# The second attention: probabilities turned by the DMA engines instead of TensorE

**Profile.** The page is one execution under the profiler, slowest core; times in us unless marked ns, Lnnn a source line. Parts: engine busy times, 40 slices in busy tenths (PEclk is TensorE's granted clock), DMA queues, the critical chain, the costliest instruction groups (busy, mean ns, idle before and its releaser), DMA issues. The chain is left out here.

```text
span 2021.6 us, 32040 instructions
## 1 busy us (share of the span) xinstructions
PE 1747.7 (86%) x11311; PEld 1057.6 (52%) x11311; DVE 1204.0 (60%) x2486; ACT 992.3 (49%) x1933; POOL 139.1 (7%) x174
## 2 busy tenths in 40 slices
PE   4999999999999985899982889888888888889993
PEld 1555545455555544744541556555555555556772
DVE  4555563646545446267776888878787887541112
ACT  1434343333434345224440888878787887621220
POOL 0000000000000000000000111111111111011003
PEclk8999999999999997899995999999999999989997
DMA  9000000000000005011105000000000000097983
GB/s 291 26 0 19 4 15 13 5 19 0 19 4 15 5 0 203 1 32 32 33 12 191 8 2 2 2 2 1 2 1 2 2 1 2 2 297 247 331 286 123
DMA packets 50177, 113.74 MB, mean 56 GB/s; under 512 B 5442, under 2 KB 11502, under 8 KB 50062
## 3 DMA queue, kind: packets, MB, share of 16 engines
q1 hardware_dynamic: 45774, 98.21, 14.8%
q0 software_dynamic: 4288, 13.90, 2.0%
HBM read 90.86 MB, written 21.23 MB: 55 GB/s over the span
## 5 line engine op out<-in xcount | busy, mean ns | idle before, releaser
L1468 DVE TENSOR_REDUCE d_mx<-d_pS 128x1 f32<-128x1024 f32 (+1 forms) x300 | 346.5, 1155 | 73.5 <-PE d_pS L1165 66.5
L1165 PE MATMUL d_pS<-K3T,d_Q3T 96*128 96x512 bf16 (+1 forms) x1152 | 316.4, 386 | 72.3 <-DVE d_mx L1468 35.0
L1354 ACT ACTIVATE d_E<-d_pS,d_nm 128x1024 int16<-128x1024 f32 (+1 forms) x300 | 349.3, 1165 | 1.5 <-PE d_pS L1165 1.5
L1362 ACT COPY d_IT<-d_pT 128x512 f32<-128x512 f32 (+1 forms) x300 | 170.4, 568 | 107.4 <-PE d_pT L1209 100.0
L351 ACT ACTIVATE a_P<-a_pS,a_nm,a_qscale 100x461 f32<-100x461 f32 x128 | 94.2, 737 | 230.3 <-DVE a_nm L458 230.2
L1209 PEld LDWEIGHTS d_pT<-identb,d_I 128*128 128x128 bf16 x2300 | 160.2, 101 | 78.8 <-issue 20.4
L1209 PE MATMUL d_pT<-identb,d_I 128*128 128x128 bf16 x2300 | 185.9, 225 | 1.6 <-DVE d_I L1485 1.0
L1165 PEld LDWEIGHTS d_pS<-K3T,d_Q3T 96*128 96x128 bf16 x1152 | 86.7, 100 | 184.5 <-DVE d_mx L1468 88.1
L456 DVE TENSOR_REDUCE a_mx<-a_pS 100x1 f32<-100x461 f32 x128 | 81.1, 634 | 104.2 <-PE a_pS L255 100.9
L1311 POOL CAST d_I<-d_E 128x840 bf16<-128x840 int16 x100 | 90.1, 901 | 569.7 <-ACT d_E L1354 569.7
L223 PE MATMUL a_pR<-a_wq,a_xnT 128*100 128x512 f32 x256 | 121.8, 621 | 5.4 <-DVE a_qr L409 4.7
(11 more groups left out here) (309 smaller groups left out, 2656.7 us busy)
## 6 DMA issues: line engine op xcount, KB each, us to landing
e_w<-in_w SPq DMA_DIRECT2D x28, 704.0 KB, 8.9
e_w<-in_w SPq DMA_DIRECT2D x28, 512.0 KB, 10.2
xslot<-d_zero SPq DMA_DIRECT2D x28, 256.0 KB, 7.8
e_got<-xslot SPq DMA_DIRECT2D x28, 256.0 KB, 5.7
yslot<-e_y POOLq DMA_DIRECT2D x28, 256.0 KB, 7.1
a_kr<-in_ctxT SPq DMA_DIRECT2D x8, 722.0 KB, 4.0
scratch<-in_ctxF SPq DMA_DIRECT2D x11, 512.0 KB, 3.7
e_w<-in_w SPq DMA_DIRECT2D x28, 192.0 KB, 13.0
```

What stands on the lines that cost most here:

```text
L1165: mm = nc.tensor.matmul(out[:, a:a + n], Q3T[:, i, :], K3T[:, i, key + a:key + a + n], start=True, stop=True)
L1354: nc.scalar.activation(E[:, i % 2, key:key + keys], pE[s][:, 0:keys], ACT.Exp, bias=nm[:, i % 2, 0:1], scale=nm[:, i % 2, 1:2], accum_out= ...
L1362: nc.scalar.copy(IT[:, i % 2, G * g:G * g + n, :].rearrange("p r t -> p (r t)").bitcast(F32), pT[bank][:, 0:n * 64]).then_inc(t_free[bank], 1)
L1468: nc.vector.tensor_reduce(mx[:, first + s:first + s + 1], pM[s][:, 0:PIECE[s][1]], AX, ALU.max)\
```

**Starting point.**

| what | value |
|---|---|
| median of 3 runs (lowest to highest) | 2020.25 us (2019.85 to 2023.99) |
| the profiled execution, its span | 2023.4 us, 2021.6 us |
| PE busy over the span | 1747.7 us (86%) |
| DVE busy | 1204.0 us (60%) |
| ACT busy | 992.3 us (49%) |
| POOL busy | 139.1 us (7%) |
| DMA | 113.74 MB moved, mean 56 GB/s |

**Reference program.**

```python
def _fq_sym(x, axis):                       # forward value only
    s = max(|x|, axis) / 127;  s = max(s, 1e-8)
    return clip(round(x / s), -127, 127) * s

def _fq_unsigned(x, axis):
    s = max(x, axis) / 255;  s = max(s, 1e-8)
    return clip(round(x / s), 0, 255) * s

def _L1_xattn_ref(x, cond, Wq, bq, Wkv, bkv, Wp, bp):
    q = (x @ Wq + bq).reshape(1, B * N, H, hd)            # 800 queries, H = 16, hd = 32
    kv = (cond @ Wkv + bkv).reshape(1, -1, 2, H, hd)      # 2888 keys, all batches together
    k, v = kv[:, :, 0], kv[:, :, 1]
    q = _fq_sym(transpose(q * hd ** -0.5), axis=-1)
    k = _fq_sym(transpose(k), axis=-1)
    v = _fq_sym(transpose(v), axis=2)
    attn = softmax(einsum('bhqd,bhkd->bhqk', q, k))
    attn = _fq_unsigned(attn, axis=-1)
    out = einsum('bhqk,bhkd->bhqd', attn, v)
    return transpose(out).reshape(B, N, C) @ Wp + bp
```

**Change tried.** All three pieces of a unit are now converted to bf16 by POOL. SP issues two transposing transfers for each unit, one for the first 16 blocks of 128 keys and one for the last 7, from I straight to IT, which has three buffers instead of two. PE no longer turns the probabilities and ACT no longer copies them. The outputs of all heads of a tile gather side by side in one PSUM bank (pV), from which DVE scales them directly, so that ACT's copy to O falls away; the other bank (pX) serves the smaller work of a tile. The values of a unit are multiplied three units after its scores. ACT takes its scale directly from qstep, which now has two buffers, as den has. The tiles are no longer a loop: every unit is written out on every engine.

```diff
@@ the queues and buffers
-        G = 8
-        GROUPS = [range(G * g, min(G * (g + 1), NK)) for g in range(3)]
+    CUT = 16
+    NU = H1 * LAST + PACK
+    LAG, NIT = 3, 3
-        qnew, qstep, nqstep = sb("qnew", [128, H1]), sb("qstep", [128, H1]), sb("nqstep", [128, H1])
+        qstep, nqstep = sb("qstep", [128, 2, H1]), sb("nqstep", [128, 2, H1])
-        IT = sb("IT", [128, 2, NK, 128], BF16)
-        O, On, OT, y = sb("O", [128, D]), sb("On", [128, D]), sb("OT", [128, KC, 128]), sb("y", [128, D])
+        IT = sb("IT", [128, NIT, NK, 128], BF16)
+        On, OT, y = sb("On", [128, D]), sb("OT", [128, KC, 128]), sb("y", [128, D])
-        pT = [ps(f"pT{i}", [128, 512]) for i in range(2)]
+        pV, pX = ps("pV", [128, 512]), ps("pX", [128, 512])

@@ sync
+            sp.wait_ge(pad_ready, 1)
+            for u in range(NU):
+                b = u % NIT
+                if u >= NIT:
+                    sp.wait_ge(v_full, u - NIT + 1)
+                sp.wait_ge(rounded, PARTS * u + 2)
+                sp.dma_start_transpose(IT[:, b, 0:CUT, :], I[:, u % 2, 0:128 * CUT]).then_inc(it_in[b], 16)
+                sp.wait_ge(rounded, PARTS * u + 3)
+                sp.dma_start_transpose(IT[:, b, CUT:NK, :], I[:, u % 2, 128 * CUT:128 * NK]).then_inc(it_in[b], 16)
+                if u == H1 * LAST - 5:
...

@@ tensor
-            def turn_probs(at, base, t, i, g):
-                u = unit(t, i)
-                if g < 2:
-                    pe.wait_ge(dve_rounded, 4 + 2 * u + g + 1)
-                else:
-                    pe.wait_ge(pool_rounded, 2 + u + 1)
-                bank = take(at, base, ("t", i, g))
-                out = pT[bank][:].bitcast(BF16)
-                for r, ch in enumerate(GROUPS[g]):
-                    mm = nc.tensor.transpose(out[:, r * 128:(r + 1) * 128], I[:, i % 2, 128 * ch:128 * (ch + 1)], identb[:])
-                mm.then_inc(t_full[bank], 1)
...
+            def values(u):
+                t, i, packed = spot(u)
+                pe.wait_ge(it_in[u % NIT], 32 * (u // NIT + 1))
+                if i == 0 and t:
+                    pe.wait_ge(O_ready, t)
                 for ch in range(NK):
                     n = KROWS[ch]
                     if packed:
...
-                        out, rhs = pT[bank][:, 0:D1], V[0:n, ch, h * D1:(h + 1) * D1]
-                    mm = nc.tensor.matmul(out, IT[0:n, i % 2, ch, :], rhs, start=(ch == 0), stop=(ch == NK - 1))
-                mm.then_inc(t_full[bank], 1)
+                        out, rhs = pV[:, i * D1:(i + 1) * D1], V[0:n, ch, i * D1:(i + 1) * D1]
+                    mm = nc.tensor.matmul(out, IT[0:n, u % NIT, ch, :], rhs, start=(ch == 0), stop=(ch == NK - 1))
+                mm.then_inc(v_full, 1)
...
-            tile(0, first=True)
-            with pe.Fori(1, LAST - 1) as t:
-                tile(t)
-            tile(LAST - 1, after_packed=True)
-            tile(LAST, packed=True)
+            for u in range(NU + LAG):
+                for s in range(PARTS):
+                    if u + 1 < NU:
+                        scores_max(u + 1, s)
+                    if u < NU:
+                        scores_exp(u, s)
+                    if s == 0:
+                        if u >= LAG:
+                            values(u - LAG)
+                    else:
+                        extra_work(extra(u), s - 1)

@@ gpsimd
-            for u in range(H1 * LAST + PACK):
-                pool.wait_ge(e_done[2], 2 + u + 1)
-                nc.gpsimd.tensor_copy(I[:, u % 2, key:key + keys], E[:, u % 2, key:key + keys]).then_inc(pool_rounded, 1)
+            for u in range(NU):
+                for s in range(PARTS):
+                    key, keys = PIECE[s]
+                    if s == 0 and u >= 2:
+
+                        pool.wait_ge(it_in[(u - 2) % NIT], 32 * ((u - 2) // NIT + 1))
+                    pool.wait_ge(e_done[s], u + 1)
+                    nc.gpsimd.tensor_copy(I[:, u % 2, key:key + keys], E[:, u % 2, key:key + keys]).then_inc(rounded, 1)

@@ scalar
-                nc.scalar.activation(E[:, i % 2, key:key + keys], pE[s][:, 0:keys], ACT.Exp,
-                                     bias=nm[:, i % 2, 0:1], scale=nm[:, i % 2, 1:2],
-                                     accum_out=den[:, i, s:s + 1]).then_inc(e_done[s], 1)
-            def copy_probs(at, base, i, g):
-                bank = full(act, at, base, ("t", i, g))
-                n = len(GROUPS[g])
-                nc.scalar.copy(IT[:, i % 2, G * g:G * g + n, :].rearrange("p r t -> p (r t)").bitcast(F32),
-                               pT[bank][:, 0:n * 64]).then_inc(t_free[bank], 1)
-            def outputs(at, base, t, i, first, packed):
...
-                    nc.scalar.copy(O[:, h * D1:(h + 1) * D1], pT[bank][:, 0:D1]).then_inc(t_free[bank], 1)
...
+                nc.scalar.activation(E[:, u % 2, key:key + keys], pE[s][:, 0:keys], ACT.Exp, bias=nm[:, u % 2:u % 2 + 1],
+                                     scale=qpack[:, i:i + 1] if packed else qstep[:, t % 2, i:i + 1],
+                                     accum_out=den[:, t % 2, i, s:s + 1]).then_inc(e_done[s], 1)

@@ vector
-                nc.vector.tensor_copy(nm[:, i % 2, 1:2], qstep[:, i:i + 1])
...
-            def rounds(t, i, s):
-                key, keys = PIECE[s]
-                dve.wait_ge(e_done[s], 2 + unit(t, i) + 1)
-                nc.vector.tensor_copy(I[:, i % 2, key:key + keys], E[:, i % 2, key:key + keys]).then_inc(dve_rounded, 1)
...
+                dve.wait_ge(v_full, H1 * t + n)
+                if t < LAST:
+                    per_head = lambda t_: t_[:].rearrange("p (h d) -> p h d", d=D1)
+                    nc.vector.tensor_tensor(per_head(On), per_head(pV), rden[:].to_broadcast([128, H1, D1]), ALU.mult)\
+                        .then_inc(O_ready, 1)
+                    return
```

More of the change, by code:

```diff
@@ L1041, in layer1_attention @@
[L1041 to L1046, removed]
-            if packed:
[L1048 to L1052, removed]
@@ L1057, in order @@
[L1057 to L1067, removed]
@@ L1069, in places @@
[L1069 to L1089, removed]
+        nm_ready, pad_ready, rounded = sem("nm_ready"), sem("pad_s"), sem("rounded")
+        it_in = [sem(f"it_in{i}") for i in range(NIT)]
+        v_full, O_ready, OT_ready = sem("v_full"), sem("O_ready"), sem("OT_s")
+        x_full, x_free = sem("x_full"), sem("x_free")
+        block = ctx.enter_context(nc.Block())
@@ new lines, in spot, with extra @@
+        def spot(u):
+            t = min(u // H1, LAST)
+            return t, u - H1 * t, t == LAST
+        def extra(u):
+            t, i, packed = spot(u)
+            if packed:
+                return {3: ("o", t - 1), 4: ("y0", t - 1), 5: ("y1", t - 1), 6: ("y2", t - 1)}.get(i)
+            before = {3: "o", 5: "y0", 6: "y1", 7: "y2"}
+            after = {2: "x", 8: "q0", 9: "q1", 10: "q2", 12: "q3a", 13 if t + 1 == LAST else 15: "q3b"}
+            if t and i in before:
+                return before[i], t - 1
+            return (after[i], t + 1) if i in after else None
@@ L1091, in _, with rows @@
+        USES = [("vT", 0)] + [(n, 0) for n in ("x", "q0", "q1", "q2", "q3a", "q3b")]
+        USES += [extra(u) for u in range(NU + LAG) if extra(u)] + [(n, LAST) for n in ("o", "y0", "y1", "y2")]
+        PLACE = {use: n for n, use in enumerate(USES)}
+        def rows(t):
+            return TROWS[t]
         @block.sync
@@ L1104, in _, with take, turn_x @@
         @block.tensor
         def _(pe):
[L1106 to L1113, removed]
+            def take(use):
+                if PLACE[use]:
+                    pe.wait_ge(x_free, PLACE[use])
+            def turn_x(t):
+                r = rows(t)
+                take(("x", t))
                 pe.wait_ge(xn_ready, t + 1)
@@ L1126, in project_q @@
-            def project_q(at, base, t, part, r):
-                if part == 0:
-                    pe.wait_ge(xnT_ready, t + 1)
[L1129 to L1135, removed]
-                out = pT[bank][:].bitcast(BF16)
+                for c in chunks:
+                    mm = nc.tensor.matmul(pX[0:r, 0:b - a], lhs[:, c, 0:r], w[:, c, a:b], start=(c == 0), stop=(c == KC - 1))
@@ new lines, in project, with project_q, project_O @@
+                if KC - 1 in chunks:
+                    mm.then_inc(x_full, 1)
+            def project_q(t, part, chunks=range(KC)):
+                if 0 in chunks:
+                    take((f"q{part}", t))
+                    pe.wait_ge(xnT_ready, t + 1)
+                project(part, xnT, wq, rows(t), chunks)
+            def project_O(t, part, chunks=range(KC)):
+                if 0 in chunks:
+                    take((f"y{part}", t))
+                    pe.wait_ge(OT_ready, t + 1)
+                project(part, OT, wp, rows(t), chunks)
@@ L1137, in turn_q @@
+            def turn_q(t, j):
+                r = rows(t)
+                take((("q3a", "q3b")[j], t))
+                pe.wait_ge(q3_ready, t + 1)
```

(189 more changed lines are left out.)

322 lines of the change are left out of this document (102 added, 220 removed).

**Forecast.** The prediction took the three score slots to set the second attention's pace: 4.4 us plus 0.6 us of small work, 5.0 us a unit. 100 units plus 15 us make 515 against 642 us, so 1893, rounded to 1895 us; range 1840 to 2000.

**Effect.** The kernel now needs 7.2% less time.

The changed kernel takes 1876.8 us (median of 4 runs, 1871.1 to 1880.3) against 2020.7 us before (4 runs, 2019.9 to 2024.0). The ratio is 0.9282, with a 95% interval of 0.9254 to 0.9310, so the change saves 144 us. The profiled execution took 1880.3 us, with a span of 1878.5 us.

A forecast was written before the change was run, and what follows sets the result against it.

The forecast's parts named there:

- The engines wait for each other in turn: Second attention, before: no engine fills its 642 us; DVE 513, ACT 518, PE 547 us busy, waiting in one fixed order.
- the ring of the score slots: Each score slot: two fills of 0.53 us, maximum 1.16, exponential 1.17, making 3.4 us; with handoffs 4.4 us a unit.
- 0.6 us for small work: Second attention: small bias instructions and each tile's work on DVE add some 0.6 us a unit, giving 5.0 us.
- four handoffs: In each score slot's round: four handoffs bring 3.4 us to an estimated 4.4 us a unit.
- what the removals alone bring: Second attention: copies (1.7 us a unit) off ACT, conversions (1.04 us) off DVE, turning off PE; 6.4 becomes 5.0 us.
- the transfers fit: Transposing transfers: conversion (3.1 us on POOL) and transfer must fit in two units, leaving 6.9 us at 5.0 us a unit.
- 8.9 us feared: Plain 704 KB transfer's landing time; as the wait behind conversion it would make a unit 6.0 us, still below 6.4.
- The way to a slower kernel: Transposing transfers one after another at 8.9 us a unit: stage 905 us, kernel 2283 us; chance of slower 0.21.

**Why the prediction was right in its number and only partly in its reasons.**

The forecast was 1895 us, 1840 to 2000, and faster with a chance of 0.76; the kernel takes 1876.8 us. The main cause of the gain is that the turning of the probabilities left the chain of waits between PE, which turned them, ACT, which copied the turned blocks, and DVE, which converted most of them. In the kernel before, without any turning instruction and any copy of turned blocks, and with the conversions moved to POOL, all else as it was, the time is 1922.1 us: 99 of the 144 us, of which some 20 are three loop passages that shrank with the turning. The second cause is the new order of the small work of each tile (projections, quantisation, output projection): with that work put back into lumps the changed kernel takes 1910.5 us, 34 us more, a part of which may be the lower granted clock of that run (0.91 against 0.94).

Point by point:

- **The engines wait for each other in turn; no one of them is full.** This was right, and the runs sharpen it. With ACT's copies cut to a sixteenth of their columns alone the old kernel took 1993.2 us, with a single matmul for each group of turns alone 1991.1 us, with both 1959.5 us, against 2021 us with neither. Neither engine alone set the pace.
- **A unit was to take 5.0 us: 4.4 us for the ring of the score slots and 0.6 us for small work.** (Each of three PSUM slots is filled twice a unit, once read by DVE for a maximum and once by ACT for an exponential; the ring is that round.) The mean interval between units is 4.86 us, but the two terms missed in opposite directions, so the nearness of the sum is in part luck. Where little of the tile's work lies (the third to eighth interval of the first tile), an interval is 3.8 to 4.4 us, 4.1 on average, and holds the 0.37 us of the bias, which the forecast had counted in the 0.6. So the ring was put too high, in it the 1.0 us for four handoffs, which no row had sized, and the rest, 0.76 us for the tile's work alone, is more than the 0.6 us. In a fast unit of 4.0 us DVE's own three maxima and bias take 3.9 us, so there DVE itself is full. With maxima over 512 columns the kernel took 1845.3 us, so the maxima are on the path; that run does not tell the round through the slots from DVE being full.
- **Failed: what the removals alone bring.** The sum went from the copies (1.7 us a unit), the conversions (1.04 us) and the turning straight to 5.0 us a unit. The old kernel with all three gone, and nothing else changed but POOL doing the conversions, took 1922.1 us, at 5.44 us a unit. Shortening the work brings less still: with narrow copies, one matmul for each group of turns and the conversions on POOL it took 1954.5 us, 67 us less than before, of which some 20 are the loop passages. Leaving the two steps out, and with them the handshakes in which ACT must pass a turned block before its next exponential and PE must have its bank back, gave another 32 us; how much of that is the handshakes and how much the work still left in the shortened steps (1.2 us of PE and 0.56 us of ACT a unit) stays open.
- **Missed: the place of the tile's work.** The 0.6 us for small work was taken as fixed by the kernel, and the forecast had no term for where that work stands. Splitting each projection in two and moving the quantisation of the queries away from the unit of the step sizes is worth 34 us, as putting it back showed. The longest interval inside a tile, that of the queries' step sizes, fell from 9.9 us in the kernel before to 7.6 us; with the work in lumps it is 9.8 us again.
- **Missed: the loop.** The forecast did not speak of it. Three intervals of 11.6 to 11.8 us, at the passages from one pass of the loop over the middle tiles to the next, became 5.2 us when those tiles were written out, and that alone gave 2007.2 us, 14 us less. The gain overlaps with the one from fewer turns, which took the same passages away.
- **Right, with the transfer mis-sized: the transfers fit.** 6.9 us were left for the transfers of a unit and 8.9 us feared, after a plain transfer. One lands 4.3 us after issue. The way to a slower kernel, transfers one after another at 8.9 us a unit, fell. At a DMA share of 1.00 (1128 to 1200 us) the engines moved 168 GB/s, so the 754 KB of a unit take 4.5 us of the 4.86 us that a unit lasts. POOL waited 45.7 us in all for transfers, but that cost nothing: cutting them to 12 of 23 blocks ended these waits and left the time at 1880.3 us.

Some 11 us remain between 1922.1 us (before, no turning) and 1910.5 us (after, lumped work); the late values in one bank, the missing copies of the outputs, the unrolling and the granted clock (0.87 and 0.91) all stand between these two kernels, and they were not told apart.

**What to carry to other kernels.**

When several engines are each four fifths busy and pass buffers round in a fixed order, look for whole steps to take out, with their handshakes, and not only for work to shorten: here the shortened steps gave 67 us and leaving them out 99 us. Then look at the intervals between equal steps: the longest of them lie where small work stands in a lump on the engine that frees the buffers, and spreading that work, with the rest of a tile's small work, gave 34 us here. A resource at 90% busy, as the DMA engines here, is not the limit until halving its load moves the time.

**What the runs showed of the hardware.**

Transposing transfers from SBUF to SBUF moved 168 GB/s at a DMA share of 1.00 (windows of the kernel after):

```profile
1128.00:1200.00 72.00, 61.30 (x605) 29.13 (x604) 63.87 (x94) 61.42 (x99) 46.95 (x48) 0.98 1.00 168
```

With half the blocks, 0.48 of share moved 80 GB/s, the same rate. Plain transfers of the stage behind it reached 332 GB/s at full share (windows of the kernel before; the share reads 1.03):

```profile
1860.00:1890.00 30.00, 30.00 (x185) 22.50 (x185) 3.46 (x5) 5.71 (x16) 2.72 (x5) 1.00 1.03 332
```

The Trainium skill, Advanced Engine Details and Errata, section X-Bar Transpose (TRN2), calls transposing transfers as fast as regular ones and expects 350 to 400 GB/s. The measurement differs: in this pattern they run at about half of the plain rate (168 against 332 GB/s), and the measurement decides.

A loop passage cost 6.6 us of interval (11.8 against 5.2 us) in a loop with all turning instructions, and nothing that the intervals show in the same loop with one matmul for each group of turns (5.1 to 5.2 us).
